# Earlier statistics, VectorE copies of q1T and a reordered second batch in a fused gated block

### What is the reference?

```python
def fake_quant(x, s, z):
    return (clip(round(x / s + z), 0, 255) - z) * s

# x (2, 512, 1024), ctx (2, 1024, 1024), float32
x = x + tanh(g_xattn) * matmul(fake_quant(layernorm(x), s1, z1), fake_quant(ctx, s2, z2))
y = layernorm(x)
base = y @ W_base.T + b_base                       # W_base (1024, 1024)
gate = softmax(y @ W_gate.T)                       # 8 experts
thr = sigmoid(y @ W_thr + b_thr) * 0.125
w = max(gate - thr, 0);  w = w / sum(w)            # sum 0 becomes 1
moe = einsum('ner,ne,eor->no', einsum('nd,erd->ner', y, A_w), w, B_w) * 2   # rank 16
x = x + tanh(g_ffn) * (base + moe)
```

### What does the change do?

- Head: VectorE makes the whole statistics of x's tiles 0 and 1 before it takes the reciprocals of the scales; the four scales and the three other parameters are copied out of PSUM by ScalarE. The mean is no longer multiplied by -1/s1 (NR1 goes): POOL's bias now comes from the product of the row's factor and 1/s1, and waits for it.
- All copies of q1T are made by VectorE; ScalarE made six of eight. The order of ScalarE's and VectorE's lists around them is new.
- Tile 0: the split of B comes before the statistics of x's tile 4.
- Batch 1: chunk CPB + 2 of the context is quantised a tile sooner, and chunks CPB + 3 and CPB + 4 move forward on ScalarE.
- From tile 1 on, `moe` for pieces 0 and 1 runs in the middle of piece 2's matmuls, and only that for piece 2 behind them.

```diff
 # POOL
-                    nc.gpsimd.tensor_tensor(scale, y, R1, ALU.mult).then_inc(coefs[i], 1)
-                    nc.gpsimd.tensor_scalar(bias, c, y, Z1, ALU.mult, ALU.add).then_inc(coefs[i], 1)
+                    if t == 0:
+                        pool.wait_ge(s_recip, 1)
+                    link(nc.gpsimd.tensor_tensor(scale, y, R1, ALU.mult))
+                    nc.gpsimd.tensor_scalar(bias, c, scale, Z1, ALU.mult, ALU.add).then_inc(coefs[i], 1)
...
-            pool.wait_ge(s_recip, 1)
 # ACT
+            act.wait_ge(scales_spread, 1)
+            nc.scalar.copy(prm[:, 0:4], bank[1][:, 256:260]).then_inc(scales_copied, 1)
             affine_q1(0)
+            affine_q1(1)
             act.wait_ge(s_recip, 2)
             affine_ctx(0)
-            affine_q1(1)
-            copy_q1T(0)
+            affine_q1(2)
             affine_ctx(1)
-            copy_q1T(1)
-            affine_q1(2)
             affine_q1(3)
             affine_ctx(2)
-            act.wait_ge(s_prm, 2)
+            act.wait_ge(params_spread, 1)
+            nc.scalar.copy(prm[:, 4:7], bank[2][:, 0:3]).then_inc(s_prm, 1)
+            act.wait_ge(s_prm, 1)
...
                     affine_ctx(CPB + 1)
+                    affine_ctx(CPB + 2)
                 if t + 2 == A1_AFTER:
                     affine_q1(MT + 2)
                     affine_q1(MT + 3)
-                    copy_q1T(MT)
-                    copy_q1T(MT + 1)
-                    affine_ctx(CPB + 2)
                     affine_ctx(CPB + 3)
+                    affine_ctx(CPB + 4)
                 if t + 1 == A1_AFTER:
-                    affine_ctx(CPB + 4)
                     affine_ctx(CPB + 5)
-                    copy_q1T(MT + 2)
-                    copy_q1T(MT + 3)
 # DVE, the head
-            for h in range(NH):
-                half_stats(0, 0, h)
-            half_stats(0, 1, 0)
-            dve.wait_ge(scales_spread, 1)
-            link(nc.vector.tensor_copy(prm[:, 0:4], bank[1][:, 256:260]))
+            ln_moments(0, 0)
+            ln_moments(0, 1)
+            dve.wait_ge(scales_copied, 1)
             nc.vector.reciprocal(R1, S1).then_inc(s_recip, 1)
-            dve.wait_ge(s_recip, 1)
-            link(nc.vector.tensor_scalar(NR1, R1, -1.0, None, ALU.mult))
-            ln_inputs(0, 0)
             nc.vector.reciprocal(R2, S2).then_inc(s_recip, 1)
-            ln_moments(0, 1, (1,))
+            ln_moments(0, 2)
             round_q1(0)
-            ln_moments(0, 2)
+            ln_moments(0, 3)
             round_q1(1)
+            copy_q1T(0)
             round_ctx(0)
-            dve.wait_ge(params_spread, 1)
-            nc.vector.tensor_copy(prm[:, 4:7], bank[2][:, 0:3]).then_inc(s_prm, 2)
-            ln_moments(0, 3)
+            copy_q1T(1)
+            round_q1(2)
             round_ctx(1)
-            round_q1(2)
             copy_q1T(2)
             round_q1(3)
             round_ctx(2)
 # DVE, the tiles of the second step
             for t in range(T):
+                if t + 1 == A1_AFTER:
+                    copy_q1T(MT)
+                    copy_q1T(MT + 1)
                 gate_max(t)
                 gate_weights(t)
...
-                if t + 1 == A1_AFTER:
-                    round_ctx(CPB + 2)
                 split_lo(("hw", t, 0))
                 if t == 0:
                     ln_moments(1, 2)
-                    ln_moments(0, MT)
                     for key in late[12:]:
                         split_lo(key)
+                    ln_moments(0, MT)
                     ln_moments(0, MT + 1)
...
                     round_ctx(CPB + 1)
+                    round_ctx(CPB + 2)
                 if t + 1 == A1_AFTER:
+                    round_q1(MT + 3)
                     round_ctx(CPB + 3)
-                    round_q1(MT + 3)
                     round_ctx(CPB + 4)
                     round_ctx(CPB + 5)
+                    copy_q1T(MT + 2)
+                    copy_q1T(MT + 3)
                 finish(t)
 # PE
-            def combined(t, i, weights=()):
+            def combined(t, i, weights=(), middle=None):
...
+                    if middle and k == KT // 2:
+                        middle()
...
-                combined(t, 2, late[12:] if t == 0 else ())
+                if t == 0:
+                    combined(t, 2, late[12:])
+                else:
+                    combined(t, 2, middle=lambda: moe(t, (0, 1)))
...
-                moe(t)
+                moe(t, (0, 1, 2) if t == 0 else (2,))
```

More of the change, by code:

```diff
@@ L179, in gated_block @@
         (R1, R2, TGX, TGF, SS, CA, D1, D1C, RROW, BROW, NBT, Z1D, D2,
-         NR1) = [con[:, i:i + 1] for i in range(14)]
+         ) = [con[:, i:i + 1] for i in range(13)]
         s_scales = sem("s_scales")
@@ L187, in gated_block @@
         scales_spread = sem("scales_spread")
+        scales_copied = sem("scales_copied")
         params_spread = sem("params_spread")
@@ L357, in ln_coefs @@
                     link(nc.gpsimd.tensor_tensor(y, ve, mhalf[:, :], ALU.pow))
-                    nc.gpsimd.tensor_tensor(scale, y, R1, ALU.mult).then_inc(coefs[i], 1)
-                    nc.gpsimd.tensor_scalar(bias, c, y, Z1, ALU.mult, ALU.add).then_inc(coefs[i], 1)
+                    if t == 0:
+                        pool.wait_ge(s_recip, 1)
+                    link(nc.gpsimd.tensor_tensor(scale, y, R1, ALU.mult))
+                    nc.gpsimd.tensor_scalar(bias, c, scale, Z1, ALU.mult, ALU.add).then_inc(coefs[i], 1)
                 else:
                     link(nc.gpsimd.tensor_tensor(scale, ve, mhalf[:, :], ALU.pow))
-                    nc.gpsimd.tensor_tensor(bias, c, scale, ALU.mult).then_inc(coefs[i], 2)
+                    nc.gpsimd.tensor_tensor(bias, c, scale, ALU.mult).then_inc(coefs[i], 1)
             n_add = [0]
@@ L432, in affine_q1 @@
                     act.wait_ge(q1_ready, t - 1)
-                act.wait_ge(coefs[0], 2 * (t + 1))
+                act.wait_ge(coefs[0], t + 1)
                 nc.scalar.activation(q1u[:, t % 2, :], xs[:, t, :], ACT.Identity, bias=cf[:, 0, t, 4:5],
@@ L450, in add_row_term @@
                                      scale=1.0).then_inc(row_added, 1)
[L452 to L459, removed]
             def scale_columns(b, h):
@@ L481, in normalise @@
                 w = work[:, t % NW, :]
-                act.wait_ge(coefs[1], 2 * (t + 1))
+                act.wait_ge(coefs[1], t + 1)
                 nc.scalar.activation(w, xs[:, t, :], ACT.Identity, bias=cf[:, 1, t, 4:5],
@@ L585, in copy_q1T @@
                 dve.wait_ge(flipped, flip_no["q1", t] + 1)
+                if t == MT:
+                    dve.wait_ge(prod_ready, NH * MT)
                 nc.vector.tensor_copy(q1T[:, :, m * P:(m + 1) * P],
@@ L610, in ln_inputs @@
                 nc.vector.tensor_scalar(cf[:, i, t, 0:1], var, EPS, None, ALU.add).then_inc(moments[i], 1)
-                nc.vector.tensor_scalar(cf[:, i, t, 2:3], mean, -1.0 if i else NR1, None, ALU.mult).then_inc(moments[i], 1)
+                nc.vector.tensor_scalar(cf[:, i, t, 2:3], mean, -1.0, None, ALU.mult).then_inc(moments[i], 1)
             def round_q1(t):
@@ L975, in flip_hw, with moe @@
                 nc.tensor.transpose(pb[:, 0:P], hw[:, :], idf[:, :]).then_inc(flipped, 1)
-            def moe(t):
+            def moe(t, pieces):
                 j = t % 2
@@ L980, in moe @@
                 hi, lo = hwTh[:, :], hwTl[:, :]
-                for i, (a, c, n) in enumerate(outp):
+                for i in pieces:
+                    a, c, n = outp[i]
                     o = bank[3 * j + i][:, a:a + n]
```

### What does the profiler show before the change?

One profiled execution on the slowest core, in us unless ns is written; L12 is line 12 of the kernel. 1 busy time (PEld: TensorE's weight loads), 2 busy tenths in 40 slices (PEclk: granted clock), 3 DMA queues, 4 the chain that ended last, 5 costly groups with the idle time before them and its releaser, 6 DMA issues.

```text
span 194.1 us, 3047 instructions
## 1 busy us (share of the span) xinstructions
PE 176.0 (91%) x1130; PEld 153.6 (79%) x1130; DVE 113.3 (58%) x281; ACT 83.4 (43%) x124; POOL 73.9 (38%) x89
## 2 busy tenths in 40 slices
PE   0394899999899799999999799999999999999992
PEld 0392444768799799999974359999999999999991
DVE  1676976889769986847894472593512503503303
ACT  2089950485795476595581104320520520500300
POOL 3343002870101395665899689036500500500400
PEclk9999999999999999999999999999999999999999
DMA  6999999499230009020011000000202002002003
GB/s 227 312 396 392 378 407 379 134 370 373 106 107 6 0 24 282 23 108 2 0 51 60 0 0 3 0 0 0 111 0 108 0 3 108 2 0 108 5 0 108
DMA packets 9471, 22.78 MB, mean 117 GB/s; under 512 B 743, under 2 KB 2151, under 8 KB 9456
## 3 DMA queue, kind: packets, MB, share of 16 engines
q1 hardware_dynamic: 9442, 22.58, 31.6%
q10 hardware_dynamic: 14, 0.00, 0.0%
HBM read 18.39 MB, written 4.19 MB: 116 GB/s over the span
## 4 chain that ended last, share of the span: by engine, by line
PE 69%; DVE 10%; POOL 8%; ACT 5%; issue 3%; DMA 2%; ACTq 1%; DVEq 0%; POOLq 0%
PE bank L962 15%; PE bank L964 15%; PE bank L963 15%; PE bank L840 9%; POOL colacc L377 7%; PE bank L950 3%; DMA rt<-in_L_xattn_x_zp_dram 2%; PE bank L922 2%; DVE st L598 2%; PE bank L990 2%; PE bank L898 2%; PE bank L983 2%; PE bank L827 2%; PE bank L985 2%; PE bank L984 1%
## 5 line engine op out<-in xcount | busy, mean ns | idle before, releaser
L962 PE MATMUL bank<-WTh,lnTh 128*128 128x388 f32 (+1 forms) x192 | 67.4, 351 | 0.0
L964 PE MATMUL bank<-WTh,lnTl 128*128 128x388 f32 (+1 forms) x192 | 65.1, 339 | 0.0
L963 PE MATMUL bank<-WTl,lnTh 128*128 128x388 f32 (+1 forms) x192 | 65.0, 338 | 0.0
L394 POOL TENSOR_TENSOR xs<-xs,tb 128x1024 f32<-128x1024 f32 x8 | 19.4, 2422 | 46.1 <-ACT xs L449 46.1
L962 PEld LDWEIGHTS bank<-WTh,lnTh 128*128 128x128 f32 x192 | 36.2, 188 | 0.6 <-DVE lnTl L654 0.2
L963 PEld LDWEIGHTS bank<-WTl,lnTh 128*128 128x128 f32 x192 | 36.2, 189 | 0.0
L964 PEld LDWEIGHTS bank<-WTh,lnTl 128*128 128x128 f32 x192 | 36.2, 189 | 0.0
L840 PE MATMUL bank<-q,q1T 128*128 128x512 bf16 x128 | 30.4, 379 | 1.7 <-ACT q1T L457 1.3
L690 DVE SCALAR_TENSOR_TENSOR xs<-bank,con,xs 128x250 f32<-128x250 f32 (+2 forms) x24 | 12.7, 568 | 20.6 <-PE bank L985 17.1
L840 PEld LDWEIGHTS bank<-q,q1T 128*128 128x128 bf16 x128 | 12.1, 98 | 15.6 <-ACT q1T L457 1.9
L388 POOL TENSOR_TENSOR xs<-xs,colbc 128x512 f32<-128x512 f32 x14 | 18.0, 1313 | 16.7 <-DVE xs L640 11.9
(11 more groups left out here) (98 smaller groups left out, 226.9 us busy)
## 6 DMA issues: line engine op xcount, KB each, us to landing
xs<-in_x_dram SPq DMA_DIRECT2D x8, 512.0 KB, 7.2
landing<-in_ctx_dram SPq DMA_DIRECT2D x8, 512.0 KB, 10.8
ring<-in_ctx_dram SPq DMA_DIRECT2D x8, 512.0 KB, 6.3
out_dram<-xs SPq DMA_DIRECT2D x7, 512.0 KB, 2.6
ring<-in_L_ffn_W_base_dram SPq DMA_DIRECT2D x4, 512.0 KB, 12.3
landing<-in_L_ffn_W_base_dram SPq DMA_DIRECT2D x4, 512.0 KB, 15.5
ring<-in_L_ffn_A_w_dram SPq DMA_DIRECT2D x1, 512.0 KB, 11.6
ring<-in_L_ffn_B_w_dram SPq DMA_DIRECT2D x1, 512.0 KB, 3.9
```

What stands on the lines that cost most here:

```text
L394: nc.gpsimd.tensor_tensor(xs[:, t, :], xs[:, t, :], tb[:, :], ALU.add).then_inc(xb_ready, 1)
L962: mm(o, hi, WTh[:, k, a:b], start=(k == 0), stop=False, skip_group_check=True)
L963: mm(o, hi, WTl[:, k, a:b], start=False, stop=False, skip_group_check=True)
L964: ins = mm(o, lo, WTh[:, k, a:b], start=False, stop=(k == KT - 1), skip_group_check=True)
```

### What were the times without the change?

| | |
|---|---|
| time, median of 3 executions | 196.91 us (195.85 to 991.76) |
| the profiled execution, its own time | 195.89 us |
| its span in the trace | 194.1 us |
| PE busy | 176.0 us (91%) |
| DVE busy | 113.3 us (58%) |
| ACT busy | 83.4 us (43%) |
| POOL busy | 73.9 us (38%) |
| chain that ended last | PE 69%, DVE 10%, POOL 8%, ACT 5% |

### What was predicted before the run?

PE was taken to bound the kernel, hardly waiting from about 22 us on; 1.7 + 1.1 + 0.3 = 3.1 us off the profiled 195.9 us gave 192.8 us, predicted as 192.9 us, range 191.3 to 195.0 us.

### Did it help?

The kernel now needs 1.7% less time.

The changed kernel takes 192.69 us (median of 4, 192.25 to 193.14), against 196.38 us for the kernel before on the same chip (median of 4, 195.39 to 991.76). The execution of 991.76 us was a slow one and is left out of the ratio. That ratio is 0.9827, with a 95% interval of 0.9804 to 0.9849, so the changed kernel is 3.4 us faster (0.0173 of 196.38). The profiled execution took 192.25 us, with a span of 190.4 us against 194.1 us.

A forecast was written before the change was run, and what follows sets the result against it.

The forecast's parts named there:

- The head's term: Before PE's first dense stretch: ScalarE relieved, VectorE the limit, last copy ending near 20.1 us; 1.7 us sooner.
- B's split: At tile 0: the split now precedes the statistics, so PE's wait for B's low part goes; 1.1 us.
- The column sums: Batch 1, on POOL, holding PE 1.0 us: at most 0.4 us freed, copies on VectorE may eat it; counted as nothing.
- The tail: At the end: one eviction left instead of two back to back, still waiting for the same last matmul; 0.3 us.
- The fear that VectorE would fall behind: Late reciprocals and column sums slowed by VectorE's copies could hold PE 3 us longer, ending near 197.5 us.

### Why was the prediction right, and where its terms were off?

The time came out as forecast, 192.69 us against 192.9 us, and in the forecast direction; but two terms of the sum were wrong by opposite amounts.

**The main cause.** The gain comes from the head, and the largest part of the head, about half, is the copies of q1T that went from ScalarE to VectorE. With the head of the change alone the kernel took 192.96 us; with everything but the head 196.10 us, which is the time of before (ratio 1.0008, interval 0.9994 to 1.0021). Taken back step by step, the head is worth this: with only the old order of ScalarE's quantisations 193.52 us, 0.8 us more than the changed kernel; with the copies of tiles 0 and 1 on ScalarE as well 195.28 us, 1.8 us more again; with the later statistics and VectorE's copies of the parameters as well 196.10 us, the last 0.8 us. These are medians of different series, in which the kernel before took 195.94 to 196.38 us, so each step is good to a few tenths. In the kernel before, a ScalarE copy took 1.0 us where VectorE's takes 0.69 us, and it stood ahead of the next tile's quantisation; in a run with the two copies and the second context chunk put back ahead of tile 2's quantisation, VectorE sat idle 3.82 us for that tile. The Trainium skill has the two copy times, in "VectorE: DVE Perf Modes", the section on the TRN2 errata: 172 cycles and one per element at 1.2 GHz for ScalarE reading PSUM, 120 cycles and one per two elements at 0.96 GHz for VectorE in its doubled mode. For 1024 elements that gives, as an estimate, 1.00 us and 0.66 us; the traces agree, with 1.008 us before and 0.684 us after on average.

**The head's term was too small by almost half.** The forecast said that ScalarE is relieved and VectorE becomes the limit, which the trace bears out, but gave it 1.7 us, with VectorE's last copy ending near 20.1 us; it ended at 18.39 us, and PE started at 18.45 us instead of 21.89 us, 3.44 us sooner. Some of that is the luck of the one execution: with the head alone PE started at 19.27 us in the profiled execution, 2.62 us sooner than before, and the times of that kernel give the head 3.0 us. Three sizes were off. The first quantisation came at 8.33 us, not 8.7 us, and the statistics of tile 3 began at 10.21 us, not 11.0 us: 0.8 us. Those statistics took 1.69 us up to the next operation (10.21 to 11.90), not 1.85 us. And the ten roundings and copies were priced at 0.7 us each with gaps, 7.25 us in all; back to back they start every 0.60 us (13.10, 13.70, 14.30 us) although each is recorded with 0.68 us, and the ten took 6.49 us with their waits (11.90 to 18.39). A record's length holds an end that overlaps the next operation, so a list is priced by its starts.

**B's split was worth nothing, not 1.1 us.** B, the experts' second matrix, is split into a high and a low part; the change does that ahead of the statistics of x's tile 4. The forecast took PE's wait of 1.1 us for the low part as time won. The wait did go, and tile 0's output products came 1.08 us sooner than the head explains; but PE then waited 1.10 us at tile 1's turned gate weights. With B's split put back behind the statistics, the old wait returned, the new one went, and the kernel took 192.83 us, the same time. The step that failed is that a wait removed is time won. Before the change the operand of tile 1's transposition had about 1 us to spare: by the distance of 0.84 us that it has in the changed kernel (72.39 to 73.23 us), it was ready near 75.54 us, an estimate from 74.70 us, and PE came at 76.49 us. That is as much as B's split gains, so nothing on the way to it could come later, and two things did. First, VectorE now begins B's split so early that it waits 0.40 us for ScalarE's high part and takes 0.19 us longer over the two blocks; all that follows in its list, down to the maximum of tile 1's gates, moved by 2.83 us where the head gave 3.44 us. With B's split put back that maximum came 0.65 us sooner after the start of the dense stretch (50.46 against 51.11 us). Second, the change put a third context chunk into ScalarE's list ahead of tile 1's exponentials, which then came 0.80 us after the start of the maximum, not 0.25 us. Together they held the operand up by 1.13 us (it came 2.31 us sooner, where the head gave 3.44 us), about the new wait. The third chunk alone was not moved back, so its share is read from the trace and not shown by a run.

**The column sums** of batch 1, which POOL adds up, were counted as zero. PE's wait for them fell from 1.0 to 0.8 us, and everything but the head together brought nothing: the zero was right.

**The tail** was put at 0.3 us, because one eviction would be left at the end instead of two. The size is about right in the traces, but not the reason. The last eviction ends 1.00 us after the last matmul's start, in the kernel before as in the changed one; what became shorter is the time from there to the end, in which the last store lands. From the start of the last matmul to the end of the span it is 4.02 and 3.84 us in the two profiled executions with three evictions at the end, and 3.42 to 3.78 us in the six with one, on average 0.4 us less. With everything but the head the time shows no gain, and the traces suggest why: PE needs 0.3 us more between the start of its dense stretch and its last matmul wherever B's split comes early (168.4 to 168.5 us against 168.1 to 168.2 us). Differences this small are not settled by the times.

**The fear that VectorE would fall behind** did not come true: the reciprocal of the scale was 0.4 us later than before (7.35 us), and the copies of batch 1 on VectorE raised neither the column sums' wait nor the time.

So 1.7 + 1.1 + 0.3 us was forecast, and 3.0 to 3.4 us, nothing or a little less, and a few tenths were found. That the sum came out was luck in part: what the head gave beyond its term made up for the 1.1 us that B's split did not give.

### What carries over to other kernels?

Where two engines share the preparation for a third, look at the stretch and not at the whole span: ScalarE was busy for 41 to 43% of the span here, and yet with two copies of 1.0 us put back into its list it was busy for all of the four microseconds that mattered (14 to 18 us), while VectorE worked for 0.86 us of them. What tells is the wait of the other engine and not the busy share, which was 3.79 us of the same 4 us in the changed kernel, with VectorE at work for 3.77 us. Price a list of operations by the distance of their starts. Before counting a removed wait as time won, look at what the waiting engine needs next, how much that has to spare and what the new order does to it: here the next operand had 1 us to spare, the change itself spent it, and the wait came back one tile later.

### What did the runs show of the hardware?

PE's first matmuls of 128 columns run at the lower of TensorE's two levels, 1.2 GHz. The eight transpositions of tile 0 took 1.06 us in the kernel before and in that of the head alone, and 0.61 us in the changed kernel's profiled execution. Their starts are 107 ns apart in the first two (128 columns at 1.2 GHz) and 56 ns in the third. The granted clock is shown as 1.00 in all these stretches, and on the page of the kernel before in all slices, but the starts tell otherwise: up to the rise, between 11.2 and 14.5 us in the eight profiled executions, the matmuls of 128 columns are 107 ns apart, although PE's steady work begins between 8.4 and 9.0 us in each. In the changed kernel the rise came at 11.7 us, ahead of the first transposition, and in the head alone at 14.5 us, behind two tiles of them, which explains that run's later dense stretch (19.27 against 18.45 us). One profiled execution can thus start its dense stretch some tenths of a microsecond sooner or later than another of the same list.

In the run with ScalarE's old order of the head and its two copies put back, the granted clock fell to 0.53 from 18 to 20 us, about the lower level again. PE had been busy for 1.13 and 0.73 us of the two stretches of 2 us before:

```profile
core 0: us, PE busy (x) PEld busy (x) DVE busy (x) ACT busy (x) POOL busy (x), PEclk, DMA share, GB/s
...
14.00:16.00 2.00, 1.13 (x11) 0.48 (x9) 0.02 (x1) 2.00 (x3) 0.23 (x1) 1.00 1.06 390
16.00:18.00 2.00, 0.73 (x10) 0.45 (x8) 1.20 (x2) 2.00 (x3) 0.00 (x0) 1.00 1.04 384
18.00:20.00 2.00, 2.00 (x10) 0.70 (x8) 1.89 (x4) 1.97 (x5) 0.00 (x0) 0.53 1.04 399
```

It was full again from 22 us on. Tile 3's transpositions took 1.06 us in it instead of 0.62 us, so part of the 3.23 us by which that run's dense stretch begins later than the changed kernel's is the clock. Such a fall is not in every execution of a list. In the run with the copies back and tile 1 still quantised early, the profiled execution had none, although PE was busy for only 1.49 us from 14 to 18 us. Over their ten executions each, the mean granted clock was 0.988 to 0.991 in four and 1.00 in six for both kernels. The executions of the first kernel with the lower mean took 195.61 to 196.09 us and the others 194.81 to 195.38 us; in the second kernel the two groups do not differ (medians 195.07 and 195.08 us).
